# A transformer layer on one Trainium2 core: queries and keys turned by DMA transposes in place of TensorE products

## The chip, the cores and the metric

The kernel runs on one core of a Trainium2 chip. The metric is the device time of one execution in microseconds (us), less is better. Times of the kernel before come from three executions, and the trace from one profiled execution.

## What is computed

Four batches of 1024 tokens of 128 numbers go through two attention layers and a mixture of experts:

```python
x = x + global_latent_attn(rmsnorm(x, norm1_w), ...)   # causal, 16 heads of 8, 4 groups of keys
x = x + local_gqa_attn(rmsnorm(x, norm2_w), ...)       # the same with a window of 32 tokens
x = _layernorm(hidden + x)
x = _layernorm(x + shared_expert(x) + sum of the 2 best of 8 experts)
```

In both attentions queries and keys are projected, rotated (rope) and normalised for each head before the scores are taken:

```python
q, k = (rope(q, BASE), rope(k, BASE))
q, k = (qk_norm(q), qk_norm(k))
scores = jnp.einsum('bhqd,bhkd->bhqk', q, k) / np.sqrt(HD)
```

## The kernel before, in words

Tokens lie in 32 tiles of 128, one token in each partition. The attention phase runs one list of steps for both layers: at most of the steps one slot of scores (1024 columns) is taken on PE (`score`), put through the exponential on ACT, masked on POOL or DVE where needed, and weighed with the values on PE some steps later (`weigh`). There are 320 slots; the first has step -29 and the last step 337. Each engine has its own list of work, in the order of the steps, and waits for the others by semaphores.

Beside the slots the tokens are prepared in 18 chunks, most of them of 4 tiles. The first three, (0,0,0), (0,0,1) and (0,0,2), hold 1, 1 and 2 tiles, so that the first scores can begin early, and (0,0,4) is the first with 4. A chunk's name is layer, batch, first tile. The tables `PREPARE`, `PREPARE_LOCAL`, `PREPARE_SMALL` and `PREPARE_FIRST` give each stage of a chunk its offset from the chunk's first step; the starts follow from the free PSUM banks and the distances in `START_DELAYS`. The stages are: square and sum, invert, scale (POOL), turn the tokens (PE), project (PE, line 1289), rotate (DVE, lines 1072 to 1089), add and square the heads (POOL, 789 and 796), sum and normalise the heads (DVE), and then the stages that the change touches:

- `split_heads` (DVE, lines 1109 to 1117) writes the normalised queries and keys as the sum of two half-precision numbers into the tile `pairs`, 5 blocks of 128 columns for each token tile: 4 of queries, 1 of keys (the high part, line 1114; the rest, line 1116).
- `pair_parts` (POOL, lines 799 to 808) copies the parts once more, so that a block holds all four products' factors: keys crossed (804), queries as they are (807).
- `turn_parts` (PE, lines 1293 to 1307) turns each block of 128x128 by a product with the identity into a PSUM bank: keys first (1300), then the queries of two tiles (1305), and of the other two.
- `move_parts` (DVE, lines 1119 to 1131) copies the turned blocks from PSUM: keys to `ks` or, in the local layer, to `k_rows` (1128), queries to `qs` (1131).
- `spread_keys` (POOL, lines 810 to 827), in the local layer, spreads `k_rows` over the blocks of `kd`.

The first score of a chunk (line 1343) waits until all its parts are out. `warm` (PE, line 1262) puts products with zeros ahead of some stages, by the table `WARM`.

SP's queue carries the loads of the start (lines 2004 to 2009, 704, 707, 711 and 729), the values of each local chunk (`send_values`, line 724: 16 transfers of 4 KB), the tokens for the router (729), and eight transfers of 2112 KB (739) that clear `x_rows` in HBM. These eight are tied to every eighth step from step 7 on and wait until so many slots are scored. After the attention SP loads rows for the experts (752, 1635).

The two clearing constants and the tables in their own words:

```python
CLEAR_ROWS_EVERY = 8
CLEAR_ROWS_AT = {CLEAR_ROWS_EVERY * (e + 1) - 1: e for e in range(EXPERTS)}
WARM = {('turn_parts', 3, 2): (7, 0), ..., ('turn_parts', 17, 2): (3, 0), ..., ('turn_parts', 2, 2): (16, 0), ...}
```

The functions that the change touches:

## Time and profile before

| | us |
|---|---|
| median of 3 executions | 655.46 |
| lowest and highest | 651.77 and 656.43 |
| span of the profiled execution | 654.1 |
| first score of the first chunk, in the trace, at | 19.58 |
| first score of chunk (0,0,4), the first of 4 tiles, at | 60.71 |
| attention done, experts' first products at | 492.92 |

The span runs from the first to the last instruction that the profile records; the median lies 1.4 us above it, and no other time of the profiled execution is given. PE is TensorE's matmul, PEld its weight load, DVE VectorE, ACT ScalarE, POOL GpSimd, SP SyncE; a q behind an engine's name is its sequencer, which issues transfers. In a timeline a row is: start, length, engine, line, operation, what is written and read, shape, count, and in brackets how long the engine was idle before it and for whom it waited.

### The profile page before, as it was taken

Reading aid. Unit: us, or ns where it says so; the run is one execution under the profiler, and the core shown is the slowest. Engines: PE = TensorE matmul, PEld = TensorE weight load, DVE = VectorE, ACT = ScalarE, POOL = GpSimd, SP = SyncE. Lnnn points to the kernel's source line nnn. Section 1 sums busy time; section 2 is a strip of 40 time slices with the busy share of each in tenths; the row PEclk is TensorE's granted clock in tenths of the full one; section 3 lists DMA queues with packets and bytes.
Section 4 is the critical chain, followed back from the end, with each engine's and each line's share of the span. In section 5 each row is a group of like instructions: output and inputs, shape, how many; then the busy total and the mean of one; then the engine's idle time right before and its main releaser. Section 6 shows DMA issues by size and latency. Waiting matters only on the chain.

```text
span 654.1 us, 17223 instructions
## 1 busy us (share of the span) xinstructions
PE 568.0 (87%) x6461; PEld 329.7 (50%) x6461; DVE 472.5 (72%) x1271; ACT 443.2 (68%) x630; POOL 373.8 (57%) x428
## 2 busy tenths in 40 slices
PE   2587999999999898888999898799989999999961
PEld 1133233243444234343434343345779999999850
DVE  3647678768997579978669889468936758644984
ACT  3576888878878887668787665673557864366654
POOL 3458554745546444743163477753587765777571
PEclk9999999899999999999999998899999989999985
DMA  8445302990000000000000011110043141246334
GB/s 237 198 133 167 101 1 70 305 294 5 3 6 3 2 18 6 18 5 19 18 2 4 4 34 44 35 39 11 5 118 86 49 116 39 80 128 174 132 100 129
DMA packets 56545, 48.02 MB, mean 73 GB/s; under 512 B 27376, under 2 KB 53648, under 8 KB 55808
## 3 DMA queue, kind: packets, MB, share of 16 engines
q1 hardware_dynamic: 45408, 35.64, 19.3%
q0 software_dynamic: 4320, 8.99, 4.0%
q10 hardware_dynamic: 6736, 2.30, 1.4%
q8 instruction: 52, 0.85, 0.6%
q14 instruction: 29, 0.24, 0.1%
HBM read 35.30 MB, written 28.92 MB: 98 GB/s over the span
## 4 chain that ended last, share of the span: by engine, by line
PE 43%; DVE 26%; issue 10%; ACT 8%; POOL 8%; DMA 3%; SPq 1%; ACTq 0%; DVEq 0%; POOLq 0%
PE ps_v L1420 11%; PE ps_gu L1908 6%; ACT prob L989 6%; PE ps_s L1370 5%; PE ps_y L1939 4%; PE ps_v L1414 3%; PE ps_gu L1911 2%; PE ps_p L1289 2%; DVE marked L188 2%; DVE prob L1175 2%; DVE sums L1137 2%; POOL prob L875 2%; PE ps_p L1262 1%; DVE local_inverse L1159 1%; DMA chosen_y<-y_rows 1%
## 5 line engine op out<-in xcount | busy, mean ns | idle before, releaser
L989 ACT ACTIVATE prob<-ps_s 128x1024 f32<-128x1024 f32 x320 | 308.4, 1024 | 87.8 <-PE ps_s L1370 63.3
L1420 PE MATMUL ps_v<-prob,va 128*32 128x512 f32 x1152 | 154.6, 616 | 5.7 <-POOL prob L875 5.7
L1370 PE MATMUL ps_s<-qs,ks 32*128 32x512 f16 x576 | 99.7, 392 | 24.2 <-ACT prob L989 17.0
L1370 PEld LDWEIGHTS ps_s<-qs,ks 32*128 32x128 f16 x576 | 24.6, 91 | 135.0 <-ACT prob L989 95.2
L1663 POOL DMA_INDIRECT y_rows<-y,to_row x71 | 69.2, 975 | 25.3 <-issue 18.0
L875 POOL TENSOR_SCALAR_AFFINE_SELECT prob<-prob 128x1024 f32<-128x1024 f32 x64 | 68.7, 1093 | 21.0 <-ACT prob L989 20.7
L1908 PE MATMUL ps_gu<-rows_t,expert_weights 128*128 128x128 f32 x568 | 70.8, 279 | 0.3 <-ACT expert_weights L1723 0.3
L1908 PEld LDWEIGHTS ps_gu<-rows_t,expert_weights 128*128 128x128 f32 x568 | 67.7, 196 | 0.5 <-issue 0.5
L1700 ACT ACTIVATE gated<-ps_gu 128x512 f32<-128x512 f32 x46 | 27.3, 596 | 52.7 <-PE ps_gu L1908 34.8
L1939 PE MATMUL ps_y<-weights,hidden_t 128*128 (+1 forms) x364 | 50.6, 284 | 6.6 <-DVE hidden_t L1802 6.5
L1802 DVE TENSOR_TENSOR hidden_t<-ps_gu,gated 128x512 f32<-128x512 f32 x46 | 31.7, 689 | 33.2 <-ACT gated L1700 33.1
L804 POOL COPY pairs<-pairs 128x128 f16<-128x128 f16 (+2 forms) x36 | 10.5, 322 | 74.8 <-DVE pairs L1116 74.7
L1159 DVE RECIPROCAL local_inverse<-ps_v 128x128 f32<-128x128 f32 x30 | 28.6, 954 | 30.4 <-PE ps_v L1414 30.2
L1939 PEld LDWEIGHTS ps_y<-weights,hidden_t 128*128 128x128 f32 x364 | 46.3, 198 | 8.1 <-issue 4.3
L789 POOL TENSOR_TENSOR roped<-roped,tsin 128x640 f32<-128x640 f32 (+2 forms) x18 | 28.2, 1568 | 33.6 <-DVE tsin L1077 33.6
L1420 PEld LDWEIGHTS ps_v<-prob,va 128*32 128x32 f32 x1152 | 25.4, 110 | 39.0 <-issue 29.5
L1723 ACT ACTIVATE expert_weights<-weights 128x512 f32 x72 | 41.4, 628 | 2.1 <-issue 2.0
L910 POOL DMA_INDIRECT x_rows<-marked,index x34 | 35.9, 1057 | 9.3 <-issue 8.5
L1175 DVE TENSOR_TENSOR prob<-prob,band 128x1024 f32<-128x1024 f32 x28 | 36.2, 1294 | 1.4 <-ACT prob L989 1.4
L1137 DVE STREAM_TRANSPOSE sums<-ps_v 128x512 f32<-128x512 f32 x32 | 22.8, 713 | 19.9 <-PE ps_v L1420 19.9
L1262 PE MATMUL ps_p<-ident_half,zeros 128*128 128x512 f16 x132 | 35.0, 400 | 1.9 <-DVE qs L1131 1.6
L781 POOL TENSOR_TENSOR xn<-marked,rstd 128x512 f32<-128x512 f32 (+2 forms) x18 | 18.0, 998 | 32.0 <-DVE rstd L1032 32.0
(236 smaller groups left out, 1031.5 us busy)
## 6 DMA issues: line engine op xcount, KB each, us to landing
x_rows<-in_blank SPq DMA_DIRECT2D x8, 2112.0 KB, 13.2
rows<-x_rows SPq DMA_DIRECT2D x72, 66.0 KB
chosen_y<-y_rows SPq DMA_DIRECT2D x8, 512.0 KB, 5.1
weights<-in_weights SPq DMA_DIRECT2D x1, 3456.0 KB, 13.5
vd<-v_rows SPq DMA_DIRECT2D x128, 4.0 KB
out<-result ACTq DMA_DIRECT2D x8, 256.0 KB, 2.3
marked<-in_hidden SPq DMA_DIRECT2D x3, 512.0 KB, 5.7
r_in<-in_hidden SPq DMA_DIRECT2D x6, 256.0 KB, 2.8
```

Source lines behind the costliest of these rows:

```text
L875: pool.affine_select(out=probs_at(n, 0, SLOT_COLS), in_=probs_at(n, 0, SLOT_COLS), compare_op=ALU.is_ge, fill=0.0, base=0, pattern=[[0, SL ...
L910: pool.indirect_dma_start(st["x_rows"], bass.IndirectOffsetOnAxis(ap=st["index"][:, t, n:n + 1], axis=0), st["marked"][:, t, :], None).the ...
L989: act.activation(probs_at(n, 0, SLOT_COLS), scores_at(n, 0, SLOT_COLS), ACT.Exp, scale=HD ** -0.5 / GAIN ** 2).then_inc(exped, 1)
L1137: dve.transpose(sums[:].rearrange("p r b v -> p (r b v)"), sums_bank(q).rearrange("p r q -> p (r q)")).then_inc(sums_turned, 1)
L1175: dve.tensor_tensor(probs_at(n, 0, SLOT_COLS), probs_at(n, 0, SLOT_COLS), band[:], ALU.mult).then_inc(banded, 1)
L1262: pe.matmul(to, st["zeros"][:], ident_half[:].unsqueeze(1).to_broadcast([P, REP, P]), start=bank is not None, stop=bank is not None)
L1370: last = pe.matmul(scores_at(n, j * BANK, BANK).rearrange("p (r q) -> p r q", r=REP), ks[b % QUERY_BATCHES][rows, kt * P:(kt + 1) * P], qs ...
L1420: last = pe.matmul(bank[g * VW:(g + 1) * VW, :, :], va[b % VALUE_BATCHES][:, kt, g, :], probs_at(n + g // 2, g % 2 * BANK, BANK).rearrange ...
L1663: pool.indirect_dma_start(y_rows, bass.IndirectOffsetOnAxis(ap=to_row[:, m, t:t + 1], axis=0), y[m][:, t, :], None).then_inc(y_sent[sent_o ...
L1723: act.activation(expert_weights[m % 2][:, t, :], weights[:, bass.ds(e, 2 * FF)], ACT.Copy).then_inc(weights_copied, 1)
L1908: last = pe.matmul(to[:, t * P:(t + 1) * P], expert_weights[m % 2][:, t, f * P:(f + 1) * P], rows_t[m % 2][:, t, :], start=True, stop=True)
L1939: last = pe.matmul(y_to[:, t, :], hidden_t[n % 2][:, f, t, :], of, start=f == 0, stop=f == 1)
```

## The change

`turn_parts` and `move_parts` are gone. In their place the new stage `land_parts` on SP issues two transposing transfers for each chunk, from SBUF to SBUF: keys as soon as POOL has crossed them, then the queries. `pairs` is split into `key_parts` and `query_parts`; `split_heads` now does keys and queries one after the other, four instructions for two, and waits until the last chunk's two transfers have landed, since both tiles have one buffer. The first score of a chunk waits for both landings, `spread_keys` for that of the keys. The layouts of `qs`, `ks` and `k_rows` follow the transfer's output. `parts_landed` in the tables has no function: it only says by which step a chunk must be ready. The three `WARM` entries of `turn_parts` (7, 3 and 16 products) are gone with it. The eight clearing transfers now follow the queries' transfer of chunks 4 to 11. All starts and slots keep their steps.

```diff
-TURNED = REP + 1
-TURNS = 3
...
-PREPARE_SMALL = [(1, 'square'), (1, 'sum'), (1, 'invert'), (1, 'refine'), (2, 'scale'), (3, 'turn_tokens'), (3, 'move_tokens'), (4, 'project', 0), (4, 'rotate', 0), (5, 'add'), (5, 'square_heads'), (6, 'sum_heads'), (6, 'invert_heads'), (7, 'normalise'), (7, 'split_heads'), (8, 'pair_parts'), (9, 'turn_parts', 2), (9, 'move_parts', 2), (10, 'turn_parts', 0), (10, 'move_parts', 0)]
+PREPARE_SMALL = [(1, 'square'), (1, 'sum'), (1, 'invert'), (1, 'refine'), (2, 'scale'), (3, 'turn_tokens'), (3, 'move_tokens'), (4, 'project', 0), (4, 'rotate', 0), (5, 'add'), (5, 'square_heads'), (6, 'sum_heads'), (6, 'invert_heads'), (7, 'normalise'), (7, 'split_heads'), (8, 'pair_parts'), (8, 'land_parts'), (10, 'parts_landed')]
...
-CLEAR_ROWS_EVERY = 8
+CLEAR_ROWS_AFTER = range(4, 4 + EXPERTS)
-CLEAR_ROWS_AT = {CLEAR_ROWS_EVERY * (e + 1) - 1: e for e in range(EXPERTS)}
...
-    SUM, SPLITS, PAIRINGS = 6, PARTS, 3
+    SUM, SPLITS, PAIRINGS = 6, 2 * PARTS, 3
...
-        v_rows, k_rows = sb("v_rows", [P, CT, KV]), sb("k_rows", [P, CN], F16)
-        pairs = sb("pairs", [P, CT, TURNED, GROUPS, QUARTERS, HD], F16)
+        v_rows, k_rows = sb("v_rows", [P, CT, KV]), sb("k_rows", [P, CT, P], F16)
+        query_parts = sb("query_parts", [P, CT, REP, GROUPS, QUARTERS, HD], F16)
+        key_parts = sb("key_parts", [P, CT, GROUPS, QUARTERS, HD], F16)
...
-            def attend(s):
-                if s in CLEAR_ROWS_AT:
-                    e = CLEAR_ROWS_AT[s]
-                    sp.wait_ge(scored, CLEAR_ROWS_EVERY * (e + 1))
+            def land_parts(chunk, k):
+
+                layer, b, c = chunk
+                n = size_of(chunk)
+                tiles = slice(c, c + n)
+                sp.wait_ge(paired, PAIRINGS * k + PARTS)
+                if b >= QUERY_BATCHES and not layer:
+                    sp.wait_ge(scored, batch_scored(b - QUERY_BATCHES))
+                if layer:
+                    after(sp, keys_out, GROUPS * local_number[chunk])
+                keys = key_parts[:, 0:n].rearrange("p t g i d -> p (t g i d)")
+                sp.dma_start(k_rows[:] if layer else ks[b % QUERY_BATCHES][:, tiles, :], keys, transpose=True
+                             ).then_inc(keys_landed, 16)
+                sp.wait_ge(paired, PAIRINGS * (k + 1))
+                queries = query_parts[:, 0:n].rearrange("p t r g i d -> p (t r g i d)")
+                sp.dma_start(qs[b % QUERY_BATCHES][:, tiles].rearrange("p t r n -> p (t r) n"), queries, transpose=True
+                             ).then_inc(queries_landed, 16)
+                if k in CLEAR_ROWS_AFTER:
+                    e = CLEAR_ROWS_AFTER.index(k)
                     sp.dma_start(x_blocks[e * CAPACITY:(e + 1) * CAPACITY, :],
                                  blank[e:e + 1, :].to_broadcast([CAPACITY, P * ROW])).then_inc(rows_cleared, 16)
 
...
             def pair_parts(chunk, k):
 
                 n = size_of(chunk)
+                pool.wait_ge(split, SPLITS * k + PARTS)
+                keys = key_parts[:, 0:n].rearrange("p t g i d -> p (t g) i d")
+                for i in range(PARTS):
+                    pool.tensor_copy(keys[:, :, PARTS + i, :], keys[:, :, 1 - i, :]).then_inc(paired, 1)
                 pool.wait_ge(split, SPLITS * (k + 1))
-                for i in range(PARTS):
-                    pool.tensor_copy(pairs[:, 0:n, REP, :, PARTS + i, :], pairs[:, 0:n, REP, :, 1 - i, :]
-                                     ).then_inc(paired, 1)
-                to_heads = pairs[:, 0:n, 0:REP].rearrange("p t s g i d -> p t (s g) (i d)")
-                pool.tensor_copy(to_heads[:, :, :, PARTS * HD:], to_heads[:, :, :, 0:PARTS * HD]).then_inc(paired, 1)
+                queries = query_parts[:, 0:n].rearrange("p t r g i d -> p (t r g) (i d)")
+                pool.tensor_copy(queries[:, :, PARTS * HD:], queries[:, :, 0:PARTS * HD]).then_inc(paired, 1)
                 issued(paired, PAIRINGS * (k + 1))
 
             def spread_keys(chunk, k):
 
                 _, b, c = chunk
-                pool.wait_ge(parts_out, turn_value(k, TURNS - 1))
+                pool.wait_ge(keys_landed, 16 * (k + 1))
...
             def split_heads(chunk, k):
 
+                n = size_of(chunk)
                 dve.wait_ge(norm, norm_value(k, "normed"))
-                after(dve, turned, turns_before(k))
-                of, cols = slice(0, size_of(chunk) * QK // HD), slice(0, size_of(chunk) * QK)
-                dve.tensor_copy(by_head[:, of, 0, :], heads(sqh[:, cols])).then_inc(split, 1)
-                dve.wait_ge(split, SPLITS * k + 1)
-                dve.tensor_tensor(by_head[:, of, 1, :], heads(sqh[:, cols]), by_head[:, of, 0, :], ALU.subtract
-                                  ).then_inc(split, 1)
-
-            def move_parts(chunk, k, j):
-                layer, b, c = chunk
-                dve.wait_ge(turned, turn_value(k, j))
-                if b >= QUERY_BATCHES and not layer:
-                    dve.wait_ge(scored, batch_scored(b - QUERY_BATCHES))
-                if j == TURNS - 1:
-                    if layer:
-                        after(dve, keys_out, GROUPS * local_number[chunk])
-                    to = k_rows[:] if layer else ks[b % QUERY_BATCHES][:, c * P:(c + size_of(chunk)) * P]
-                    dve.tensor_copy(to, side_keys(chunk)).then_inc(parts_out, 1)
-                    return
-                first, width = (c + 2 * j) * P, min(2, size_of(chunk) - 2 * j) * P
-                dve.tensor_copy(qs[b % QUERY_BATCHES][:, :, first:first + width], side_parts(chunk, j)[:, :, 0:width]).then_inc(parts_out, 1)
+                after(dve, keys_landed, 16 * k)
+                after(dve, queries_landed, 16 * k)
+                normed = sqh[:, 0:n * QK].rearrange("p (t h d) -> p t h d", t=n, d=HD)
+                done = SPLITS * k
+                for parts, of in ((key_parts[:, 0:n], normed[:, :, HEADS:, :]), (query_heads[:, 0:n], normed[:, :, 0:HEADS, :])):
+                    dve.tensor_copy(parts[:, :, :, 0, :], of).then_inc(split, 1)
+                    dve.wait_ge(split, done + 1)
+                    dve.tensor_tensor(parts[:, :, :, 1, :], of, parts[:, :, :, 0, :], ALU.subtract).then_inc(split, 1)
+                    done += PARTS
 
...
-            def turn_parts(chunk, k, j):
-
-                warm("turn_parts", k, j)
-                pe.wait_ge(paired, PAIRINGS * (k + 1))
-                take_side(bank_for[chunk, "turn_parts", j], parts_out, turn_value(k, j))
-                if j == TURNS - 1:
-                    for t in range(size_of(chunk)):
-                        last = pe.transpose(side_keys(chunk)[:, t * P:(t + 1) * P],
-                                            pairs[:, t, REP].rearrange("p g i d -> p (g i d)"), ident_half[:])
-                else:
-                    for t in range(min(2, size_of(chunk) - 2 * j)):
-                        for r in range(REP):
-                            last = pe.transpose(side_parts(chunk, j)[:, r, t * P:(t + 1) * P],
-                                                pairs[:, 2 * j + t, r].rearrange("p g i d -> p (g i d)"), ident_half[:])
-                last.then_inc(turned, 1)
-
...
                 if qt == chunk[2] and (kt == qt and pair == 0 or kt is None):
-                    pe.wait_ge(parts_out, turns_before(chunk_number[chunk] + 1))
+                    pe.wait_ge(queries_landed, 16 * (chunk_number[chunk] + 1))
+                    pe.wait_ge(keys_landed, 16 * (chunk_number[chunk] + 1))
                     if layer:
                         pe.wait_ge(keys_out, GROUPS * (local_number[chunk] + 1))
...
-                                     ks[b % QUERY_BATCHES][rows, kt * P:(kt + 1) * P], qs[b % QUERY_BATCHES][rows, :, qt * P:(qt + 1) * P],
+                                     ks[b % QUERY_BATCHES][rows, kt, :], qs[b % QUERY_BATCHES][rows, qt],
...
-                qs=[both.enter_context(nc.sbuf_tensor(f"qs{b}", [P, REP, S], F16)) for b in range(QUERY_BATCHES)],
-                ks=[both.enter_context(nc.sbuf_tensor(f"ks{b}", [P, S], F16)) for b in range(QUERY_BATCHES)],
+                qs=[both.enter_context(nc.sbuf_tensor(f"qs{b}", [P, TPB, REP, P], F16)) for b in range(QUERY_BATCHES)],
+                ks=[both.enter_context(nc.sbuf_tensor(f"ks{b}", [P, TPB, P], F16)) for b in range(QUERY_BATCHES)],
```

PE at the start of the program, from the first chunk's parts to the third chunk's: before (ps_p is a PSUM bank beside the scores' ps_s, pairs the parts, xn and xt the scaled tokens, wall the projection)

```order
L1300 MATMUL ps_p<-ident_half,pairs 128x128
L1305 MATMUL ps_p<-ident_half,pairs 128x128 x4
L1370 MATMUL ps_s<-qs,ks 128x512 x2
L1276 MATMUL ps_p<-ident,xn 128x128 x2
L1370 MATMUL ps_s<-qs,ks 128x512 x2
L1300 MATMUL ps_p<-ident_half,pairs 128x128
L1289 MATMUL ps_p<-wall,xt 128x192 x2
L1305 MATMUL ps_p<-ident_half,pairs 128x128 x4
L1370 MATMUL ps_s<-qs,ks 128x512 x4
```

and now the same place, where a line number is that of the changed kernel:

```order
L1344 MATMUL ps_s<-qs,ks 128x512 x2
L1266 MATMUL ps_p<-ident,xn 128x128 x2
L1344 MATMUL ps_s<-qs,ks 128x512 x2
L1279 MATMUL ps_p<-wall,xt 128x192 x2
L1344 MATMUL ps_s<-qs,ks 128x512 x4
```

The products with `pairs` are gone; the rest keeps its order, so the third chunk's tokens (L1266) and projection (L1279) still stand behind the first chunk's scores.

SP at the start, before:

```order
L707 DMA ids<-in_ids 128x32
L711 DMA x_rows<-in_blank 16x8448
L729 DMA r_in<-in_hidden 128x4x128
L739 DMA x_rows<-in_blank 32x2x8448 x3
L724 DMA vd<-v_rows 32x4x8 x16
```

and now:

```order
L690 DMA ids<-in_ids 128x32
L694 DMA x_rows<-in_blank 16x8448
L712 DMA r_in<-in_hidden 128x4x128
L729 DMA_TRANSPOSE ks<-key_parts 128x1x128
L733 DMA_TRANSPOSE qs<-query_parts 128x4x128
L729 DMA_TRANSPOSE ks<-key_parts 128x1x128
L733 DMA_TRANSPOSE qs<-query_parts 128x4x128
L729 DMA_TRANSPOSE ks<-key_parts 128x2x128
L733 DMA_TRANSPOSE qs<-query_parts 128x8x128
L729 DMA_TRANSPOSE ks<-key_parts 128x4x128
L733 DMA_TRANSPOSE qs<-query_parts 128x16x128
```

The transfers of the first four chunks stand on SP's queue directly behind the loads of the start, and the clearing transfers come after the fifth chunk.

## Rows read from the trace of the kernel before

**Rows 1.** Busy time of each engine, part 1 of the page.

```profile
PE 568.0 (87%) x6461; PEld 329.7 (50%) x6461; DVE 472.5 (72%) x1271; ACT 443.2 (68%) x630; POOL 373.8 (57%) x428
```

**Rows 2.** Windows, 65 to 455 us: the sum and mean of four stretches.

```profile
sum 390.00, PE 354.46 PEld 151.07 DVE 303.83 ACT 293.16 POOL 206.86; mean PE 88.61 PEld 37.77 DVE 75.96 ACT 73.29 POOL 51.72
```

**Rows 3.** Chain that ended last, in order of time: start, us, what.

```profile
92.37 0.55 PE ps_p L1305 x8
...
474.89 0.61 PE ps_p L1305 x8
```

**Rows 4.** Timeline of the start: first scores of chunks, and what gates them.

```profile
15.74 0.29 PE L1300 MATMUL ps_p<-ident_half,pairs 128*128 128x128 f16 x1 [1.47 <-POOL pairs L807]
...
19.58 0.61 PE L1370 MATMUL ps_s<-qs,ks 32*128 32x512 f16 x2 [3.12 <-DVE qs L1131]
...
26.45 0.61 PE L1370 MATMUL ps_s<-qs,ks 32*128 32x512 f16 x4 [0.52 <-DVE qs L1131]
...
33.41 0.61 POOL L807 COPY pairs<-pairs 128x512 f16<-128x512 f16 x1
...
38.15 0.39 PE L1370 MATMUL ps_s<-qs,ks 32*128 32x512 f16 x2 [0.79 <-DVE qs L1131]
...
52.55 3.75 POOL L842 TENSOR_SCALAR_AFFINE_SELECT half_band<-half_band 32x64 f16<-32x64 f16 x8
...
57.93 0.40 PE L1300 MATMUL ps_p<-ident_half,pairs 128*128 128x128 f16 x4 [1.09 <-POOL pairs L807]
...
60.71 0.39 PE L1370 MATMUL ps_s<-qs,ks 32*128 32x512 f16 x2 [0.17 <-DVE qs L1131]
```

**Rows 5.** Timeline of SP's queue: start, us of issuing, transfers.

```profile
9.18 1.86 SPq L707 DMA_DIRECT2D weights<-in_weights  x1
...
13.71 0.57 SPq L729 DMA_DIRECT2D r_in<-in_hidden  x1
...
461.59 10.48 SPq L724 DMA_DIRECT2D vd<-v_rows  x16
```

**Rows 6.** Transfers of SP's queue: KB each, us from issue to landing.

```profile
w_router<-in_w_router SPq DMA_DIRECT2D x1, 4.0 KB, 11.8
...
chosen_y<-y_rows SPq DMA_DIRECT2D x8, 512.0 KB, 5.1
```

**Rows 7.** The tile r_in: landing of its six transfers; the longest is the first.

```profile
DMA to landing us min/median/max: 2.6/2.8/13.7
```

**Rows 8.** DMA in 285 to 303 us: packets, MB, share of 16 engines.

```profile
q1 hardware_dynamic: 2304, 0.07, 6.5%
```

**Rows 9.** Groups by line: busy us, mean ns of one, idle before and releaser.

```profile
L1262 PE MATMUL ps_p<-ident_half,zeros 128*128 128x512 f16 x132 | 35.0, 400 | 1.9 <-DVE qs L1131 1.6 <-DVE k_rows L1128 0.3
...
L1131 DVE COPY qs<-ps_p 128x1024 f16<-128x1024 f16 (+1 forms) x33 | 21.8, 664 | 6.1 <-PE ps_p L1305 6.0
...
L1305 PE MATMUL ps_p<-ident_half,pairs 128*128 128x128 f16 x256 | 20.3, 223 | 2.3 <-DVE va L1089 1.3 <-DVE k_rows L1128 0.8 <-DVE ks L1128 0.2
...
L1300 PE MATMUL ps_p<-ident_half,pairs 128*128 128x128 f16 x64 | 6.8, 224 | 3.6 <-POOL pairs L807 3.6
...
L1128 DVE COPY ks<-ps_p 128x512 f16<-128x512 f16 (+2 forms) x10 | 3.6, 361 | 8.3 <-PE ps_p L1300 8.3
...
L1128 DVE COPY k_rows<-ps_p 128x512 f16<-128x512 f16 x8 | 3.3, 408 | 0.6 <-PE ps_p L1300 0.6
```

**Rows 10.** The tile pairs: ns min/median/max, first and last start, forms.

```profile
L1114 DVE CAST pairs<-sqh x18: 244/494/495, 14.3 to 468.7; 128x640 f16<-128x640 f32 x15, 128x160 f16<-128x160 f32 x2, 128x320 f16<-128x320 f32 x1
L1116 DVE TENSOR_TENSOR pairs<-sqh,pairs x18: 325/825/827, 14.6 to 469.3; 128x640 f16<-128x640 f32 x15, 128x160 f16<-128x160 f32 x2, 128x320 f16<-128x320 f32 x1
```

**Rows 11.** Timeline of the last chunk's keys, queries and first score.

```profile
470.63 1.03 POOL L807 COPY pairs<-pairs 128x1024 f16<-128x1024 f16 x1
...
474.81 2.60 POOL L824 COPY kd<-k_rows 32x512 f16<-32x512 f16 x4 [0.63 <-DVE k_rows L1128]
...
477.50 0.60 PE L1357 MATMUL ps_s<-folding 128*128 128x128 f16 x4 [0.40 <-issue]
```

36 lines of the change are left out of this document (14 added, 22 removed).

## The prediction

> **What bounds the kernel now.** I read the page's busy shares first, then windows of the attention phase, then the chain that ended last in order of time, and last the timelines of the start and of the last chunk. PE is the fullest engine, 568 of 654.1 us, and DVE and ACT stand at 72% and 68% [rows 1]. From 65 to 455 us, where the slots run, PE is busy 354 of 390 us, DVE 304 and ACT 293 [rows 2]: three engines near their limit that hand the chain to each other, so work taken off PE and DVE there shortens the time by part of its length, not by all. The chain says how large a part it can be: after 65 us it holds 26 pieces of the removed kinds (lines 1300, 1305, 1128, 1131), together 13.3 us, the first and the last of which stand in [rows 3].
>
> The start is another matter. Until about 60 us no engine is full. The first scores of the chunks come when their parts are ready: 19.58, 26.45, 38.15 and 60.71 us [rows 4]. There a chain of latencies sets the time, and the step from "parts paired" to "first score" is a link of it: 15.74 to 19.58 in the first chunk, and 57.93 to 60.71, thus 2.8 us, in the first chunk of 4 tiles [rows 4].
>
> **What is removed.** PE loses 256 + 64 transposes, 20.3 + 6.8 = 27.1 us busy, and DVE 33 + 10 + 8 copies, 21.8 + 3.6 + 3.3 = 28.7 us [rows 9]. PE also loses 26 of the 132 products with zeros, 35.0 x 26/132 = 6.9 us [rows 9]; those only filled waits or held up what stood behind them. Nothing else fills the removed work's places. Of the chain's 13.3 us I count two thirds, 9 us, as gained after 65 us: where DVE gave a piece, another is close behind: in the mean stretch of 97.5 us PE is busy 89, DVE 76 and ACT 73 us [rows 2]. The bounds are 0 and 13.3, with some 2 more if the products with zeros were in the way.
>
> **What DVE gets.** `split_heads` has two instructions more for each of 18 chunks. Their fixed part follows from two shapes: 160 columns take 244 ns and 640 take 494, so 0.16 us are fixed; 325 and 825 give 0.16 as well [rows 10]. That is 18 x 0.32 = 5.8 us on an engine at 78% [rows 2]. Of it I put 1 us on the path; bounds 0 and 5.8. POOL's copies are the same three. The relief after 65 us is thus 9 - 1 = 8 us.
>
> **What a transposing transfer takes.** The trace has none, so it is bounded. From below: 512 KB, the size of a full chunk's queries, land in 5.1 us as an ordinary transfer [rows 6]. From above: the only transfers from SBUF to SBUF are those of `vd`, in pieces of 32 bytes: 2304 packets take 6.5% of 16 engines in 18 us, or 8.1 ns of one engine each [rows 8]. Turned, 128 rows of 256 bytes become columns, and if each write is a piece of 32 bytes there are 16384 of them: 16384 x 8.1 ns / 16 = 8.3 us, and a small transfer's 2.6 us to land [rows 7] makes 10.9. If each piece pays for its read and its write, it is 2 x 8.3 + 2.6 = 19.2. The far end is issuing: SP takes 10.48 us for 16 `vd` transfers of 4 KB [rows 5], and at that pace 512 KB are 128 x 0.655 = 84 us. I take 10 us for a full chunk's queries with the keys ahead of them and 4.2 us for 128 KB, since `vd` is nearest in kind (SBUF to SBUF, same queue); 5.1, 20 and 84 stay as ends.
>
> The Trainium skill speaks both ways here. "Vector Engine: DVE Perf Modes", section "The three transpose paths", gives 1309 ns for one 128x128 block by DMA and 390 ns by TensorE; at 16 blocks one after the other that would be an estimated 20.9 us for the queries. "Advanced Engine Details and Errata", section "X-Bar Transpose (TRN2)", says that transposing transfers are as fast as ordinary ones, which would leave the 5.1 us end. No row of this trace decides between them; the first would end where rival B ends, the second at rival C.
>
> **The start, chunk by chunk.** Transfers of one queue wait their turn: `w_router`, 4 KB, takes 11.8 us to land behind the 3456 KB of weights [rows 5, 6], and the first `r_in`, issued at 13.71, is the longest of its kind with 13.7 us [rows 5, 7], so the queue's backlog ends at 27.4. The first chunk's two transfers (160 KB) are issued near 15.7, behind all of it. They land at 27.4 + 1.6, about 29, where the first score now comes at 19.58: +9.5 us.
> The second chunk's `split_heads` stands behind the landing (one buffer): 29.0, 0.9 for four small DVE instructions, 0.5 on POOL, 4.2 to land, 34.6 against 26.45: +8.
> The third chunk's tokens and projection stand on PE behind the first chunk's scores, so its parts are late by the same 9.5: paired at 33.41 + 0.61 = 34.0 before [rows 4], now at 43.5, and 256 KB take about 6.2 us to land: 49.7 against 38.15, +11.5. (Before, 4.1 us lay between the two, in which PE also ran the 16 products with zeros.)
> The fourth chunk, of 4 tiles, is projected on PE behind that score; its parts are paired at 57.9 + 11.5 = 69.4 and land 10 us later: 79.4 against 60.71, +18.7. POOL's constants (3.75 us at 52.55 [rows 4]), which held the pairing up, can now run in the gap, -1.5. So +17 us at the fourth chunk, with bounds +8 (transfers at 5.1 us, some slack) and +37 (20 us). TensorE runs two score products in 0.61 us at 19.58 and in 0.39 at 38.15 [rows 4]; the longer gaps and the lost 16 products can hold it at the slow pace longer, which I leave in the range as 0 to 3 us.
>
> **The middle.** From the fifth chunk to the last but one the parts are paired 19 or more steps ahead of their first score. A step is about 1.23 us (step -5 at 60.71 and step 334 at 477.50 [rows 4, 11]), so that is 23 us: cover for 10 and even 20 us. `spread_keys` on POOL comes 6 steps, 7 us, after the transfer is issued and needs the keys alone, 4.2 us; at the 20 us rate it would take 7 and begin to hold POOL. The clearing transfers, now behind the queries of chunks 4 to 11, have the 12 and more steps to the next chunk. I count 0.
>
> **The last chunk.** SP issues `vd` until 461.59 + 10.48 = 472.07 [rows 5], so the last keys, paired shortly before 471, go out then and land at 476.3; the spread takes 2.6 us [rows 11], to 478.9. The queries go out near 472.6 and land at 482.6. The last four slots begin at 477.50 [rows 11]: +5.1 us. The PE and DVE work that goes here gives about 2 back: +3, bounds -1 and +13. The experts follow directly and pass it on.
>
> **Sum.** +17 (start) - 8 (middle) + 3 (end) = +12 us on the span of 654.1: 666 us, and with the 1.4 us by which the median of the runs lies above it 667.5. I say 667. By the ends of this mechanism's own costs (landing 8 to 13 us, relief 5 to 12) it is 658 to 677.
>
> **Rivals.**
> B, slow transposes: each piece pays for reading and writing, 20 us for a full chunk. Then the chunks' first scores are late by 12.6, 13.6, 19.7 and 37 us, the end by 13: 654 + 37 + 13 - 8 = 696, and 697 with the runs' distance. For it: `vd` shows that small pieces are paid by the piece. Against it: those have 32 bytes on both sides, here one side has 256. Its far end, issuing at 84 us a chunk, would put over 15 x 60 us on the path, which gives more than 1500 us; 3 in 100 of its chance.
> C, fast transposes: 5.1 us for the queries, as an ordinary transfer. First scores late by 8, 5.5, 7.6 and 9.9 us, the end by 0: 654 + 10 - 8 = 656, with 1.4 657.5. The backlog of 27.4 us stays whatever a transfer costs. For it: 640 KB are little for 16 engines. Against it: no row shows small pieces at that rate.
> D, the relief wins: transfers as in C, the whole 13.3 us of the chain go and 2 us of products with zeros, and POOL's constants and ACT's clearing fill the start, which is then late by 8 only: 654 + 8 - 15 = 647, 648.5 with 1.4. It needs a start under +9 and a relief over 13. For it: PE and DVE lose 34 and 29 us of work, more than twice what the chain shows. Against it: a chain cannot get shorter than its other links.
> That the change doesn't do what it says can be left out: the order shows all products with the parts gone.
>
> **How the numbers follow.** Forecast 0.52, B 0.22, C 0.16, D 0.10. A measurement of this kernel tells about 1% (6.5 us) from no change, as its three runs lie 4.7 us apart. Faster by over 1%: D, 0.10. Within 1% (649 to 662): C and the low edge of the forecast, 0.16 + 0.05 = 0.21. Slower: 0.47 + 0.22 = 0.69. The range leaves out half of B and a part of D: 650 to 695; the forecast's own is 658 to 677.
>
> **What would show it.** In the trace after: first score near 29 and not 19.6 us (if it stays near 20, the queue isn't served in turn, and the start's terms fall); the fourth chunk's first score near 79; full queries landing 8 to 13 us after issue (5: C, 20: B); no wait of PE for landings from 90 to 450 us, and that stretch shorter by 8 us; the last four slots near 477.5 + 12 and waiting for the queries. Wrong it is if the fourth chunk's first score comes before 70 us or if the middle shrinks by more than 13 us.

## The result and the profile after

The changed kernel takes 677.68 us (median of 4 runs, 669.63 to 679.18), the kernel before 655.94 in the runs beside it: a ratio of 1.0298 with a 95% interval of 1.0229 to 1.0367. It is slower by about 20 us (19.5 by the ratio, 21.7 by the medians). The forecast was 667.0 within 650 to 695. The ratios in this document compare undisturbed runs alone and leave out one run of experiment c (681.47 us) and two of n (668.31 and 669.52), while medians and ranges are of all runs. The profiled execution took 677.03 us, with a span of 675.3 against 654.1.

Busy time of each engine, part 1 of the page after, answers to [rows 1]:

```profile
PE 557.3 (83%) x6115; PEld 313.1 (46%) x6115; DVE 456.2 (68%) x1256; ACT 443.1 (66%) x630; POOL 381.1 (56%) x428
```

PE has only 10.7 us less to do than in [rows 1], though 34 us of transposes and products with zeros are gone: what is left takes longer. DVE has 16.3 us less, POOL 7.3 more. The reason for PE's shows in the windows; their columns are busy us and number of instructions of PE, PEld, DVE, ACT and POOL, then the granted clock as a share of 2.4 GHz, the DMA share and GB/s. Before, 60 to 490 us:

```profile
60.00:490.00 430.00, 390.91 (x5104) 179.49 (x5100) 330.86 (x817) 315.72 (x386) 235.63 (x257) 0.98 0.17 46
```

After, the same stretch, and three short ones in it:

```profile
60.00:490.00 430.00, 374.36 (x4480) 155.50 (x4481) 314.62 (x808) 311.44 (x381) 234.30 (x257) 0.95 0.29 73
...
65.40:72.00 6.60, 2.92 (x24) 0.42 (x20) 4.10 (x12) 2.24 (x4) 5.50 (x14) 0.99 0.52 99
72.40:82.50 10.10, 9.64 (x40) 3.58 (x40) 2.12 (x6) 5.82 (x6) 4.71 (x14) 0.50 0.01 2
...
325.00:331.80 6.80, 5.66 (x98) 2.21 (x98) 1.34 (x3) 1.02 (x1) 1.09 (x2) 0.50 0.01 2
```

From 65.4 to 72.0 us PE was busy for 2.9 of 6.6 us, waiting; from 72.4 to 82.5 it was granted 1.2 GHz. By the trace's record of the granted clock such stretches add up to 44 us between 60 and 490 us; before, to 14.

The start, in the timeline after (compare [rows 4, 5]; start, us, engine, line, what, and in brackets the idle time before it and what ended that):

```profile
13.58 0.57 SPq L712 DMA_DIRECT2D r_in<-in_hidden  x1
...
15.40 1.21 SPq L729 DMA_TRANSPOSE ks<-key_parts  x1
16.67 6.39 SPq L733 DMA_TRANSPOSE qs<-query_parts  x1
28.93 0.61 PE L1344 MATMUL ps_s<-qs,ks 32*128 32x512 f16 x2 [14.55 <-DMA qs<-query_parts]
29.00 0.18 DVE L1118 CAST key_parts<-sqh 128x32 f16<-128x32 f32 x1 [8.04 <-DMA qs<-query_parts]
...
33.66 0.61 PE L1344 MATMUL ps_s<-qs,ks 32*128 32x512 f16 x4 [1.28 <-DMA qs<-query_parts]
...
45.78 0.61 PE L1344 MATMUL ps_s<-qs,ks 32*128 32x512 f16 x2 [4.04 <-DMA qs<-query_parts]
...
68.25 1.84 SPq L733 DMA_TRANSPOSE qs<-query_parts  x1
72.60 0.61 PE L1344 MATMUL ps_s<-qs,ks 32*128 32x512 f16 x2 [2.97 <-DMA qs<-query_parts]
```

The first scores of the four chunks come 9.4, 7.2, 7.6 and 11.9 us later than in [rows 4]. PE waits for the queries each time, and DVE's split for the second chunk waits 8.0 us, since there is one buffer of parts. The transfers themselves are quick, by the groups of DMA issues (transfers, median us from issue to landing):

```profile
qs<-query_parts SPq DMA_TRANSPOSE x18, 4.3
ks<-key_parts SPq DMA_TRANSPOSE x10, 2.4
k_rows<-key_parts SPq DMA_TRANSPOSE x8, 2.4
```

512 KB of queries, turned, land in 4.3 us; ordinary 512 KB took 5.1 [rows 6].

Two more places. Around slot 220, POOL's spreading copies (L824) now stand ahead of the two selects (L875) that PE waits for:

```profile
320.39 3.49 POOL L824 COPY kd<-k_rows 32x512 f16<-32x512 f16 x4 [0.16 <-POOL r_rstd L899]
323.95 2.13 POOL L875 TENSOR_SCALAR_AFFINE_SELECT prob<-prob 128x1024 f32<-128x1024 f32 x2
...
326.14 1.93 PE L1394 MATMUL ps_v<-prob,va 128*32 128x512 f32 x8 [4.43 <-POOL prob L875]
```

And the last chunk (compare [rows 11]):

```profile
480.54 10.62 SPq L707 DMA_DIRECT2D vd<-v_rows  x16
...
491.26 1.24 SPq L729 DMA_TRANSPOSE k_rows<-key_parts  x1
492.55 1.99 SPq L733 DMA_TRANSPOSE qs<-query_parts  x1
493.77 2.60 POOL L824 COPY kd<-k_rows 32x512 f16<-32x512 f16 x4 [0.80 <-DMA k_rows<-key_parts]
...
496.90 1.04 PE L1332 MATMUL ps_s<-folding 128*128 128x128 f16 x4 [3.30 <-DMA qs<-query_parts]
```

The keys go out 0.1 us behind `vd`, the queries land 4.3 us after their issue, and PE then takes 1.04 us for what took 0.60 in [rows 11], at the lower clock.

**Where the time goes.** The attention has 320 slots, each with one exponential of 128x1024 on ACT, in the same order in all kernels here. How much later slot n's exponential starts than in the kernel before, read from the 320 rows of ACT in each profiled execution (before: slot 0 at 20.2, slot 319 at 484.0 us), is the ruler for everything below. The letters are those of the experiments. Each row is one execution, not a median: f2 and e are the slowest of their six, c is the fastest.

```
slot                    0     6    21    27    50    80   120   130   160   210   230   260   300   315   319   span
changed kernel       +9.3  +7.9 +12.8 +15.2 +15.2 +15.1 +13.8 +15.3 +14.5 +13.2 +18.7 +18.7 +19.2 +19.1 +22.1  +21.2
f2  loads late       -0.3  -0.5  +4.1  +6.4  +6.4  +9.4  +8.1  +9.3  +8.5  +7.3 +12.9 +12.9 +13.3 +13.3 +16.4  +16.8
e   transposes kept  +8.7  +7.1 +10.3 +12.0 +13.7 +12.8 +13.3 +13.6 +12.9 +12.8 +14.9 +15.0 +16.4 +15.6 +18.4  +24.0
c   first 4 by PE    +0.1  +0.4  +0.2  +0.2  +0.2  -1.1  -2.4  -2.7  -4.1  -2.7  +3.2  +8.1  +7.5  +7.4  +8.1  +13.3
h   c, transp. kept  +0.1  -0.4  -0.0  -0.0  -0.0  -0.9  -0.6  +4.2  +3.5  +3.7  +5.8  +8.2  +9.7  +9.2  +9.9   +8.6
n   middle alone     +0.2  +0.5  +0.3  +0.3  +0.3  -1.5  -2.8  -3.2  -3.8  +0.5  +3.4  +4.5  +4.3  +4.1  +5.1   +6.2
b   all by PE        +0.2  +0.5  +0.3  +0.3  +0.3  +0.5  +0.8  +6.9  +8.5  +8.8  +9.0  +9.1 +10.6 +10.7 +11.6   +9.9
j   b, old clearing  +0.0  +0.6  +0.4  +0.4  +0.4  +0.6  +0.9  +1.0  +1.2  +1.5  +1.7  +1.7  +3.3  +3.8  +4.7   +1.5
k   old clearing     +9.2  +7.7 +12.6 +15.1 +15.1 +22.0 +20.7 +21.9 +21.1 +19.8 +25.4 +25.4 +25.8 +25.7 +28.7  +26.5
```

In the changed kernel the start costs 15.2 us (all of it by slot 27), the stretch to slot 210 gives 2.0 back, the one from 210 to 230 takes 5.5, the end 3.0. In c and e another 5.2 and 5.6 us come after slot 319; experiment h comes back to them.

### The profile page after: what moved, and what is told of

It reads as the page before. It is cut to its first block, busy times and chain, and to the rows that moved or that the text cites. A ratio compares the mean times of both kernels' runs of the same rounds, so it can differ in the third digit from the quotient of the medians.

```text
span 675.3 us, 16505 instructions
## 1 busy us (share of the span) xinstructions
PE 557.3 (83%) x6115; PEld 313.1 (46%) x6115; DVE 456.2 (68%) x1256; ACT 443.1 (66%) x630; POOL 381.1 (56%) x428
## 4 chain that ended last, share of the span: by engine, by line
PE 39%; DVE 25%; issue 10%; ACT 9%; POOL 7%; DMA 6%; SPq 2%; ACTq 0%; DVEq 0%; POOLq 0%
PE ps_v L1394 9%; ACT prob L989 7%; PE ps_gu L1882 6%; PE ps_s L1344 5%; PE ps_y L1913 4%; DMA qs<-query_parts 4%; PE ps_v L1388 3%; PE ps_gu L1885 2%; PE ps_p L1279 2%; DVE prob L1165 2%; DVE local_inverse L1149 2%; DVE marked L185 2%; PE ps_s L1336 2%; SPq L707 1%; DMA chosen_y<-y_rows 1%
## 5 line engine op out<-in xcount | busy, mean ns | idle before, releaser
L989 ACT ACTIVATE prob<-ps_s 128x1024 f32<-128x1024 f32 x320 | 308.3, 1024 | 111.2 <-PE ps_s L1344 82.5
L1394 PE MATMUL ps_v<-prob,va 128*32 128x512 f32 x1152 | 160.3, 640 | 13.9 <-POOL prob L875 12.4
L1344 PE MATMUL ps_s<-qs,ks 32*128 32x512 f16 x576 | 102.0, 402 | 49.9 <-ACT prob L989 23.1
L875 POOL TENSOR_SCALAR_AFFINE_SELECT prob<-prob 128x1024 f32<-128x1024 f32 x64 | 69.0, 1096 | 25.1 <-ACT prob L989 24.6
L1882 PEld LDWEIGHTS ps_gu<-rows_t,expert_weights 128*128 128x128 f32 x568 | 66.3, 192 | 0.4 <-issue 0.4
L804 POOL COPY key_parts<-key_parts 128x128 f16<-128x128 f16 (+2 forms) x36 | 16.7, 491 | 72.0 <-DVE key_parts L1120 72.0
L1913 PE MATMUL ps_y<-weights,hidden_t 128*128 (+1 forms) x364 | 49.2, 278 | 6.7 <-DVE hidden_t L1776 6.6
L788 POOL TENSOR_TENSOR roped<-roped,tsin 128x640 f32<-128x640 f32 (+2 forms) x18 | 26.8, 1486 | 36.0 <-DVE tsin L1077 35.6
L1279 PE MATMUL ps_p<-wall,xt 128*128 128x192 f32 x128 | 31.8, 374 | 3.1 <-DVE v_rows L1083 1.7
```

The source lines that it names most:

```text
L875: pool.affine_select(out=probs_at(n, 0, SLOT_COLS), in_=probs_at(n, 0, SLOT_COLS), compare_op=ALU.is_ge, fill=0.0, base=0, pattern=[[0, SL ...
L989: act.activation(probs_at(n, 0, SLOT_COLS), scores_at(n, 0, SLOT_COLS), ACT.Exp, scale=HD ** -0.5 / GAIN ** 2).then_inc(exped, 1)
L1279: last = pe.matmul(side_projected(chunk, h)[:, t, 0:PROJ], xt[:, at_col:at_col + P], st["wall"][chunk[0]][:], start=True, stop=True)
L1344: last = pe.matmul(scores_at(n, j * BANK, BANK).rearrange("p (r q) -> p r q", r=REP), ks[b % QUERY_BATCHES][rows, kt, :], qs[b % QUERY_BAT ...
L1394: last = pe.matmul(bank[g * VW:(g + 1) * VW, :, :], va[b % VALUE_BATCHES][:, kt, g, :], probs_at(n + g // 2, g % 2 * BANK, BANK).rearrange ...
L1882: last = pe.matmul(to[:, t * P:(t + 1) * P], expert_weights[m % 2][:, t, f * P:(f + 1) * P], rows_t[m % 2][:, t, :], start=True, stop=True)
```

## The experiments

The ratios are to the kernel before, in the same runs, each with its 95% interval; the changed kernel stands at 1.0298.

**a: the spreading copies at their old step.**

```
-PREPARE_LOCAL = [... (24.0, 'land_parts'), (30, 'spread_keys'), (31, 'parts_landed')]
+PREPARE_LOCAL = [... (24.0, 'land_parts'), (32, 'spread_keys'), (33, 'parts_landed')]
```

> The changed kernel with one number of the second layer's table put back: spread_keys at offset 32 and not 30 (the landing mark at 33). In the changed kernel's trace POOL runs the four spreading copies (3.49 us at 320.39) ahead of the two selects of line 875 (323.95), TensorE waits 4.43 us for the selects at 326.14, and the slots from 220 on are 6.6 us later than before against 12.5 up to slot 219. Order theory: the copies again stand behind the selects, the jump at slots 219 to 221 is gone, and the time falls by 5 to 7 us, to 671 to 673. Clock theory (the stretch at the lower granted clock from 325 to 332 us is the cause, and the order on POOL only its neighbour): the jump stays or moves elsewhere and the time falls by less than 2 us. Landing theory (the copies wait for the keys' transfer, issued at 314.26): two steps more change nothing at slot 220, same time.

Measured: 676.78 us, 1.0315 (1.0270 to 1.0360). The order is back and PE waits less at that place, in the timeline of a:

```profile
321.46 3.12 POOL L875 TENSOR_SCALAR_AFFINE_SELECT prob<-prob 128x1024 f32<-128x1024 f32 x2
324.63 1.08 PE L1394 MATMUL ps_v<-prob,va 128*32 128x512 f32 x4 [1.66 <-POOL prob L875]
```

The step from slot 210 to 230 is +2.8 in place of +5.5, but between slots 190 and 200 a new +2.3 has come, where the granted clock falls to 1.2 GHz for 3.4 us at 285.8 and again at 299.5. The order theory was right on the wait and wrong on the time: a wait of 2.8 us less gave nothing.

The run shows one thing more. Up to 131 us its engines do the same instructions in the same order as in the changed kernel. But here PE was granted 1.2 GHz for 6.8 us from 118.6, and in the changed kernel it was not. The windows of a, and then those of the changed kernel at the same slots:

```profile
100.00:118.60 18.60, 14.98 (x106) 4.50 (x102) 15.22 (x39) 16.35 (x24) 11.54 (x13) 1.00 0.66 185
118.60:125.40 6.80, 6.79 (x28) 2.13 (x28) 4.38 (x13) 3.27 (x5) 2.05 (x2) 0.50 0.82 248
```

```profile
101.00:119.70 18.70, 15.10 (x110) 4.49 (x102) 15.32 (x39) 16.45 (x24) 11.63 (x13) 1.00 0.67 188
119.70:126.50 6.80, 6.77 (x50) 2.63 (x54) 5.38 (x15) 5.59 (x8) 2.85 (x4) 1.00 0.82 238
```

From slot 59 to 63, a goes from +14.0 to +15.9 and the changed kernel from +15.1 to +14.0. So with the same program a fall of 6.8 us cost 3.0 us, and where the falls come differs from one execution to the next. Differences of 2 to 3 us between rows of the table that have such a fall between them say nothing about the change by themselves.

**f and f2: SyncE's loads behind the fourth chunk's transfers.** f moves them (batches 2 and 3 of x, the experts' inputs, blank rows, first r_in); f2 also makes POOL's routing constants later, the last two lines.

```
+            def load_rest():
+                for b in range(2, B):
...
+                for name in ("weights", "w_router", "bias", "constants", "ids"):
...
+                load_routed(0)
             def land_parts(chunk, k):
...
+                if k == 3:
+                    load_rest()
-ROUTE_CONSTANTS_AT = -1
+ROUTE_CONSTANTS_AT = 30
```

> The changed kernel with SyncE's ordinary loads that nothing needs early (batches 3 and 4 of x, expert weights, router, bias, constants, ids, blank rows, first r_in) issued behind the fourth chunk's transposing transfers. Queue theory (the first two transposing transfers wait for the loads ahead of them in the same queue; their own cost is 2.4 and 4.3 us): first score at 19 to 22 us and not 28.9, the fourth chunk's at 62 to 67 and not 72.6, the time 6 to 9 us shorter, 669 to 672. Rival (a transposing transfer's own latency sets the start): first score at 26 or later, time within 2 us of the changed kernel's. Second rival (the loads, now later, collide with the middle or hold up the routing): first score early, but the slots from 100 on are no earlier than in the changed kernel.

Measured: 680.25 us, 1.0366 (1.0330 to 1.0402). Slot 0 stood at -0.4, slot 27 at +4.8, and slot 30 at +10.8: POOL waits for `ids`, which I had made late.

> f_loads_late with POOL's routing constants made at step 30 and not -1. In f_loads_late the first score came at 19.8 us as in the kernel before, but at 67.8 us POOL began to wait 11.5 us for ids, which the later loads had made late, and the slots from 28 on lost 8 us by that. Queue theory: slot 0 within 1 us of the kernel before, no such wait, slot 50 at +4 to +8 against the kernel before (the rest of the start is the transfers' own 2 to 4 us a chunk and the lower clock in it), time 669 to 673. Rival (the start's loss is made good only to come back, as the clock falls again wherever TensorE waits): slot 50 at +5 but the end at +18 or more, time 675 or more.

Measured: 669.36 us, 1.0196 (1.0160 to 1.0232), 8.3 us better than the changed kernel by the medians, 6.7 by the ratios. The first transfers, in f2's timeline:

```profile
15.50 1.22 SPq L735 DMA_TRANSPOSE ks<-key_parts  x1
16.76 1.25 SPq L739 DMA_TRANSPOSE qs<-query_parts  x1
19.28 0.61 PE L1351 MATMUL ps_s<-qs,ks 32*128 32x512 f16 x2 [4.80 <-DMA qs<-query_parts]
```

Issued at the same time as in the changed kernel, they land 3.8 us after the first issue and not 13.5; the second is issued in 1.25 us and not in 6.39. The queue theory holds, with 9.6 us at slot 0. What is left at slot 27, +6.4, are the waits for landings that have nothing ahead of them (1.7, 4.3 and 3.0 us of PE for chunks 2 to 4) and 20 us at the lower clock between 35 and 74.

**g: 23 of the 26 dropped products with zeros put back, ahead of scores that wait.**

```
-WARM = {('weigh', 37): (6, 1),
+WARM = {('score', 6): (16, 0), ('score', 20): (7, 0), ('weigh', 37): (6, 1),
```

> The changed kernel with 23 of the 26 dropped products with zeros put back on TensorE, 16 ahead of the third chunk's first score and 7 ahead of the fourth chunk's, where it waits 4.04 and 2.97 us for the queries' landing. Clock theory (with the transposes and these products gone the granted clock falls to its lower level, 1.2 GHz, for 10 us at 72 us, which adds 3.3 us between slots 18 and 27, and more later): the stretch at 72 us is shorter or gone, slots 27 and on are 2 to 4 us earlier, time 673 to 676. Rival (waits, not the clock, set these slots, and the products only stand in the way): slots 6 and 20 as before or later by up to 2 us, time 677 to 680.

Measured: 683.05 us, 1.0407 (1.0363 to 1.0450), longer than its rival's bound. The 16 products ran 5.31 us and not in the 4.04 us of the wait, so slot 6 went to +10.8, and PE was still granted the lower clock from 44 to 48, 61 to 68 and 75 to 82 us. This form of the clock theory fell: products put into a wait did not mend the start.

**c: the first four chunks by TensorE and VectorE.** The old functions come back for some chunks, written for the new layout:

```
+BY_PRODUCTS = {(0, 0, 0), (0, 0, 1), (0, 0, 2), (0, 0, 4)}
             def land_parts(chunk, k):
+                if chunk in BY_PRODUCTS:
+                    if k in CLEAR_ROWS_AFTER:
+                        sp.wait_ge(paired, PAIRINGS * (k + 1))
+                        clear_rows(k)
+                    return
+            def turn_parts(chunk, k, j):
...
+                        last = pe.transpose(side_parts(chunk, j)[:, 0, t * P:(t + 1) * P],
+                                            key_parts[:, t].rearrange("p g i d -> p (g i d)"), ident_half[:])
+            def move_parts(chunk, k, j):
...
+                    dve.tensor_copy(to, side_parts(chunk, j)[:, 0, 0:n * P].rearrange("p (t n) -> p t n", n=P)).then_inc(keys_landed, 16)
```

> The changed kernel with the first four chunks' parts turned by TensorE and copied by VectorE as in the kernel before (with the 23 products with zeros ahead of them); the other 14 chunks by transposing transfers. Theory of the start (the first four chunks lose 15 us, the jump at slot 220 6.6 and the end 3, the relief in the middle gives only 2 to 3 back): slot 27 is within 2 us of the kernel before, the whole is 14 to 16 us shorter than the changed kernel, 661 to 664. Rival of the clock in the middle (most of the relief is eaten because TensorE has less work there whatever the start did): the same start, and slot 219 at or above its time before. Rival of the relief (the late start itself hid the relief): slot 219 is 5 us or more ahead of before and the time is 657 or less.

Measured: 673.15 us, 1.0272 (1.0223 to 1.0321), not the 661 to 664 of the theory. Slot 27 is at +0.2: the start is made good, and the relief shows by itself for the first time, -4.1 at slot 160, with no product of PE waiting for a landing until the last chunk. Then it is lost: +1.2 at 170, +5.9 from 210 to 230, +3.7 from 250 to 260. The last of these is the experiment's own: without the transposes the plan gives a side bank to other stages, and a product with zeros waits for it 2.24 us. Its runs get longer as the granted clock gets lower: 669.2 us at a mean of 0.957, 670.5 at 0.956, 671.6 at 0.952, 674.7 and 678.4 at 0.942, 681.5 at 0.935. That shows that the two go together, not which is the cause.

**b and j: everything by TensorE and VectorE, in the changed kernel's layout.** `BY_PRODUCTS = set(CHUNK_ORDER)`, all 26 products with zeros back; j also puts the eight clearing transfers back to steps 7 to 63.

> The changed kernel's buffers, layouts, split into four instructions, clearing transfers and plan, but with every chunk's parts turned by TensorE and copied by VectorE at the old places, with the 26 products with zeros: no transposing transfer is left. Theory (transfers in place of products are what costs, the new layout and split cost 1 us): 655 to 659 us, slots within 2 us of the kernel before at every place. Rival (the changed layout or the clearing transfers' new places carry part of the loss): 661 us or more.

Measured: 665.95 us, 1.0154 (1.0125 to 1.0182). That is the rival's side (661 or more, by the layout or the clearing transfers' new places); 6 us of it come at one place, in the timeline of b:

```profile
189.10 1.05 PE L1472 MATMUL ps_v<-prob,va 128*32 128x512 f32 x2
192.86 1.06 PE L1472 MATMUL ps_v<-prob,va 128*32 128x512 f32 x6 [2.72 <-issue]
```

PE stops between the second and the third product of one weigh, for which no instruction waits on anything. The windows of b there:

```profile
184.00:188.00 4.00, 3.93 (x105) 1.86 (x106) 3.97 (x8) 2.12 (x3) 1.76 (x2) 1.00 0.96 355
188.00:190.10 2.10, 2.10 (x16) 0.79 (x14) 2.00 (x7) 1.88 (x4) 1.38 (x2) 1.00 0.97 265
190.10:192.90 2.80, 0.08 (x4) 0.04 (x5) 1.94 (x4) 0.36 (x1) 1.95 (x1) 1.00 0.17 14
192.90:196.00 3.10, 3.10 (x14) 0.93 (x14) 0.77 (x2) 1.25 (x2) 0.00 (x0) 0.65 0.11 7
```

The 16 DMA engines are 96% busy, with a clearing transfer and `vd`, up to 190.1 us, and only 17% while PE stands.

> b_allpe (all chunks by TensorE and VectorE in the changed kernel's buffers) with the eight clearing transfers at their old steps 7, 15, ... 63 and not behind the pairing of chunks 4 to 11. b_allpe came out at 666 and not at 655 to 659; 6 of its 10 us arise between slots 120 and 130: TensorE stands 3.63 us from 189.2 us on with nothing to wait for in the middle of one weigh, while a clearing transfer and 14 of vd keep the 16 DMA engines 96% busy (184 to 188 us), and then runs 6.8 us at the lower clock. Theory of the clears (TensorE's instructions come by the same engines and wait behind a clearing transfer): no such stall, slots 130 to 315 at +0.5 to +3, time 656 to 660. Rival (the split into four and the waits of the new layout cost it, and the stall only sits there): the stall moves or stays, 663 or more.

Measured: 659.98 us, 1.0046 (1.0025 to 1.0068), slot 130 at +1.0. Without the clearing transfer there the stall is gone, and with it 6 us (7.1 by the ratios). The theory was that PE's instructions wait behind the transfer, and the record of DMA packets bears it out. Both traces have 52 packets on the queue q8, of the kind "instruction", and the eleventh starts at 186.9 us in j and at 190.6 in b, 3.7 us later, just behind the clearing transfer and inside the stall. By queue from 190.1 to 192.9 in b (packets, MB, share of 16 engines):

```profile
q1 hardware_dynamic: 774, 0.02, 15.2%
q8 instruction: 1, 0.02, 2.2%
```

Whose instructions the packet brought is not recorded. What is left is the price of the layout, the split into four and its waits together: 3.8 us at slot 315, 3.0 by the ratio (1.6 to 4.5 by its interval).

**h and e: transposes kept, results unused.** TensorE makes the transposes and the products with zeros as before and nothing reads them; the parts go by transfer, and `spread_keys` is at its old place. In h the first four chunks go by TensorE and VectorE, in e none.

```
+DEAD = True
             def turn_parts(chunk, k, j):
...
+                else:
+                    take_side(bank, None, 0)
+                    side_free[bank] = None
```

> The kernel c_first4pe (first four chunks by TensorE, 14 by transposing transfers) with TensorE's transposes of the 14 chunks and the 3 products ahead of the last one kept too, their result used by nothing, and spread_keys at its old place; VectorE's copies stay away. c_first4pe was 4 us ahead of the kernel before at slot 160 and 8 us behind it at slot 319, with the lower granted clock in 31 us up to 490, and its runs went from 669 us at a mean clock of 0.957 to 678 at 0.942. Clock theory (TensorE without the transposes falls to 1.2 GHz, and that eats what the relief gives): the lower clock is seen in 15 us or less up to 490, slot 315 is within 2 us of the kernel before or ahead of it, time 654 to 661. Rival (the transfers themselves, by waits or traffic, cost after slot 200, and the clock only follows): clock and time as in c_first4pe or longer by the transposes' 13 us on the path, 670 or more.

Measured: 667.50 us, 1.0139 (1.0083 to 1.0194), between the two expectations. It has the stall of b in small (PE stops for 1.83 us ahead of 190.8, and slots 120 to 130 lose 4.8), loses 4.5 from 210 to 260, and is at the lower clock for 31 us up to 490 (27 from 60 on), not 15 or less: as much as c, so it decides nothing about the clock. It does price the relief. At slot 120, ahead of the stall, j is at +0.9, h at -0.6 and c at -2.4: DVE's copies gone are worth 1.5 us by then, PE's transposes gone 1.8.

And h is 8.7 us shorter than c by the ratios, whose intervals don't touch, though PE has 14 chunks' transposes more to do. In the two traces none of that stands before slot 319 (h +9.9, c +8.1); it comes after it, where c loses another 5.2 us, e 5.6, and h gains 1.3. In c and e PE stops there, as in b, in the middle of one weigh with nothing to wait for. In c:

```profile
495.57 0.44 PE L1466 MATMUL ps_v<-prob,group_ones 128*32 128x64 f32 x23 [1.73 <-issue]
500.36 0.34 PE L1466 MATMUL ps_p<-prob,vd 128*32 128x64 f32 x14 [1.83 <-issue]
```

In e the stops are 1.34 and 2.47 us. They are 3.6 and 3.8 of the 5.2 and 5.6 us, while SP's queue carries the experts' rows. The longest such stop there is 1.0 us in the changed kernel and 0.9 in h. What sets their place and length is not shown.

> The changed kernel with all of TensorE's transposes and the 26 products with zeros kept, their result used by nothing (every chunk's parts still go by transposing transfer; spread_keys at its old place). Clock theory: the stretches at the lower clock between 60 and 490 us (44 us in the changed kernel, 14 before) go back to 25 us or less, the start keeps its queue wait (slot 0 +9, slot 27 +12 to 15), and the whole is 668 to 673 us. Rival (TensorE's relief was worth 9 us or so and is now taken back, the clock is no matter): 682 or more.

Measured: 675.95 us, 1.0293 (1.0260 to 1.0325); stretches at the lower clock 29 us, not 44. Neither expectation was met: 25 us or less and 668 to 673 us for the clock, 682 or more for its rival. Put back, 34 us of PE's work do not make the changed kernel slower: e is 3.7 us ahead of it at slot 319 and loses that behind it, by the stops above. The windows of e against those after: PE busy 388.60 and 374.36 us.

```profile
60.00:490.00 430.00, 388.60 (x4787) 171.87 (x4780) 317.64 (x804) 310.12 (x378) 234.38 (x251) 0.97 0.29 73
```

**k: the clearing transfers alone at their old steps.**

```
+            def attend(s):
+                if s in CLEAR_ROWS_AT:
+                    sp.wait_ge(scored, CLEAR_ROWS_EVERY * (e + 1))
+                    sp.dma_start(x_blocks[...], blank[...]).then_inc(rows_cleared, 16)
```

> The changed kernel with nothing altered but the eight clearing transfers, back at their old steps 7 to 63. Its trace shows no stall of TensorE without a wait, so by the theory that only the stall makes the clears matter the time stays within 2 us of 677.7. Rival (the clearing transfers delay the transposing ones and values near them, or, at their old places in the full stretch of the start, the fourth and fifth chunks' parts): the former would make it 3 us or more faster, the latter slot 27 to 50 later by 2 us or more and the time 680 or more.

Measured: 683.16 us, 1.0402 (1.0372 to 1.0433), so the theory was wrong and the rival's direction right. The loss is at slot 70 to 80, 8 us where the changed kernel loses 1, in its timeline:

```profile
128.26 0.62 SPq L702 DMA_DIRECT2D x_rows<-in_blank  x1
128.93 1.27 SPq L738 DMA_TRANSPOSE k_rows<-key_parts  x1
130.24 7.26 SPq L742 DMA_TRANSPOSE qs<-query_parts  x1
...
138.46 2.60 POOL L833 COPY kd<-k_rows 32x512 f16<-32x512 f16 x4 [7.84 <-DMA k_rows<-key_parts]
```

One clearing transfer ahead of the keys holds POOL for 7.84 us. The move of the clearing transfers, part of the change, is worth 5.5 us to it by the medians, 6.8 by the ratios; it is needed only because the parts travel by the same queue.

**m and n: transfers in the middle alone.** First four chunks and last by TensorE, 13 by transfers, `spread_keys` at its old offset; m with the clearing transfers at their old steps, n with them behind the chunks and one product with zeros moved to the other side bank (`('weigh', 135): (1, 1)` to `(1, 0)`).

> Transposing transfers in the middle alone: the first four chunks and the last by TensorE and VectorE, the 13 between by transfers, clearing transfers at their old steps, spread_keys at its old offset, the 26 products with zeros. If the relief of the middle (4 us by slot 160 in c_first4pe) holds once start, end and both side effects are away: slot 160 at -3 to -5, slot 315 at -1 to -5 and the time 650 to 656, the first version at or below the kernel before. Clock theory (in c_first4pe TensorE fell to 1.2 GHz at 286, 306, 364, 399 and 426 us, and slot 315 stood at +7.4): the falls stay, slot 315 at +2 to +7, time 658 to 664. Rival of the transfers' own cost (waits on landings in the middle): PE or POOL waits for DMA there add up to 2 us or more.

Measured: 670.43 us, 1.0203 (1.0155 to 1.0251): k's loss again (POOL waits 6.1 us, and slots 70 to 80 lose 4.7) and c's at slot 260.

> m_mid with two side effects of its own taken out: the clearing transfers stay behind chunks 4 to 11, as in the changed kernel (at their old steps they stood ahead of the fifth and sixth chunk's keys, POOL waited 6.1 us for those in m_mid and slot 80 lost 4.7 us), and the one product with zeros ahead of weigh 135 goes to the other side bank (without the transposes the plan gave its bank to the routing's ranks, TensorE waited 2.24 us for VectorE there, and slot 260 lost 4.7 us with the clock's fall). So: first four chunks and last by TensorE, 13 by transfers, spread_keys at its old offset. If the relief of the middle holds: slot 160 at -3 to -4, slot 315 at -4 to +2 and the time 652 to 659. Clock theory (TensorE, with less to do, falls to 1.2 GHz at other places in their stead): slot 160 the same, but slot 315 at +3 to +7 and the time 660 to 667, at a lower granted clock for 30 us or more before 490.

Measured: 662.69 us, 1.0067 (1.0025 to 1.0108), runs from 657.07 (clock 0.967) to 669.52 (0.957). Slot 160 is at -3.8, 5.0 ahead of j, which differs in the middle's 13 chunks, the steps of the clearing transfers and the bank of that one product; by slot 230 n is 1.7 behind j, and by slot 315 the two are level (+4.1 and +3.8). By the ratios too, 1.0067 and 1.0046 with overlapping intervals, no gain is left. That is what the clock theory expected, with 31 us at the lower clock before 490. The windows of n where the lead is lost:

```profile
262.00:282.60 20.60, 16.57 (x259) 7.05 (x260) 19.27 (x49) 14.03 (x19) 12.50 (x14) 1.00 0.13 29
282.60:292.80 10.20, 10.16 (x109) 6.08 (x111) 3.79 (x12) 5.01 (x5) 4.38 (x3) 0.50 0.33 56
...
309.90:316.70 6.80, 6.00 (x99) 2.24 (x100) 4.06 (x6) 1.55 (x2) 3.17 (x5) 0.50 0.01 2
```

The kernel before, where PE has the transposes too, at the same slots:

```profile
262.00:282.60 20.60, 18.16 (x288) 8.80 (x280) 19.06 (x47) 14.66 (x19) 11.23 (x11) 1.00 0.05 15
282.60:292.80 10.20, 8.56 (x144) 5.07 (x145) 7.12 (x21) 6.62 (x8) 7.43 (x7) 1.00 0.04 3
```

In the 20.6 us ahead of n's first fall PE is busy for 80% and DVE for 94%; before, it is 88% and 93%, and no fall comes. No version with transfers beats the kernel before.

## Why the prediction was right in sign and 10.7 us short

677.68 us lies inside 650 to 695, but 0.7 above the 658 to 677 of the forecast's own mechanism: the wider range held because it made room for slow transposes, and they did not come. On the span the forecast was +12 and the profiled execution has +21.2.

**The backlog of SP's queue: right.** First score forecast near 29, seen at 28.93; f2 takes the loads away and gets 19.28.

**What a transposing transfer takes: mis-sized.** I took 10 us for a full chunk's queries and 4.2 for 128 KB; they land in 4.3 and 2.4. It is the end of rival C. "Advanced Engine Details and Errata" of the Trainium skill, section "X-Bar Transpose (TRN2)", says that transposing transfers are as fast as ordinary ones, and this trace agrees (4.3 us turned, 5.1 ordinary). The 1309 ns a block of "VectorE: DVE Perf Modes" of the Trainium skill, section "The three transpose paths", are not the pace of blocks in one transfer: here 16 blocks of 128x128 land in 4.3 us, 0.27 us each. That is most of why the fourth chunk's first score came at 72.6 and not 79: +11.9 in place of +17.

**The clock in the start: left in the range as 0 to 3 us, measured 3.3.** From the fourth chunk's first score to slot 27 the shift grows from +11.9 to +15.2, in the 10 us at 1.2 GHz at 72 us. With it the start's sum is 15 where 17 was forecast: two errors that nearly cancel, which is luck.

**The middle: the step that failed.** Forecast -8; it was -2.0 from slot 50 to 210, then +5.9 to slot 315, thus +4. Where nothing else disturbs it, the relief comes at the pace that was counted: n and j put it at 5.0 us by slot 160, for 8 of the 13 chunks, where 9 us for 14 were forecast. The failed step is that two thirds of the chain's 13.3 us would be kept to the end. By slot 315 n is level with j, so nothing is kept. Among what takes it is PE's clock: 1.2 GHz for 44 us between 60 and 490 us in the changed kernel, 31 in c and n, 29 in e, 17 in j and 14 before. A fall of 6.8 us cost 3.0 us with the same program (a). In the changed kernel the slots lose 1.1 us over the fall of 6.8 us at 137 (slots 70 to 80) and 1.5 over that of 3.4 us at 205 (slots 120 to 130), each the relief of about two chunks. That PE's removed work was worth nothing in sum is shown by e (put back, no slower). That taking the work away brings the falls is supported by e, by the runs of c and by n's windows, but h keeps the work and has 27 us of them all the same (7 behind its stall), so how the loss is shared between the clock and the waits stays open. The other mis-sized term is DVE's: the layout and the split in four with its waits cost 3 to 3.8 us (j), and 1 was counted. The transfers' cover in the middle was right: no product of PE waits for a landing there, in the changed kernel or in c, and POOL once, 0.4 us.

**The spreading copies: not seen.** I gave `spread_keys` no cost because its keys land in time. They do; but the table moves it ahead of the selects. It costs PE 4.43 us of wait, of which a took 2.8 away, without a gain in time.

**The end: +3 forecast, +3.0 measured** (slots 315 to 319), and that is luck. The forecast was +5.1 for the late queries less 2 of relief. But the last four slots' first product came 19.4 us later than before (496.90 against 477.50), and slot 315 already stood at +19.1: the wait for the queries, less the work taken away, put in 0.3 us. In c the same wait, 3.6 us, ends at +0.7, no more than j's +0.9 without any transfer. The rest goes with the clock: these slots lose 2.8 to 3.1 us in the changed kernel, e and f2, where 1.2 GHz was granted within them, and 0.7 in c and h, where it was not.

**The rivals.** B's 20 us transfers did not come. C had the transfer's price right and its time, 657.5, wrong by 20 us, because it kept the relief of 8 us. D needed a relief over 13.

## What to carry to other kernels

Work taken off an engine pays only if the time that it frees is not lost elsewhere: here 34 us of TensorE's work put back (e) made the kernel no slower. Before a step is moved to a DMA queue, read what that queue holds at each of its times: here 7 to 8 us of 20 came from bulk loads ahead of two small transfers, and clearing transfers ahead of the keys would have cost 5.5 more. A control that undoes only the central idea and keeps the rest (b, j) is worth its run first: it showed 3 us that belonged to the layout, and one stall that no reading of the diff would find.

## What was not expected of the hardware

- Issuing waits for the queue: the same transfer of 128 KB is issued in 1.25 us with nothing ahead and in 6.39 with the loads ahead; 512 KB in 1.9 and, behind clearing transfers, in 7.26.
- PE can stop in straight code with nothing to wait for: 2.7 us in b, just after the 16 DMA engines had been 96% busy with other transfers and with an instruction packet 3.7 us later than in j, and then it gets 1.2 GHz for 6.8 us; 1.8 us in h, and twice 1.3 to 2.5 us at the end of the attention in c and e.
- The same program, with PE 81% busy in the 18.6 us before, was granted 2.4 GHz in one execution and 1.2 in another, at a price of 3.0 us for 6.8 (experiment a).
- POOL's copies of 128x128 took 0.52 us for two behind DVE's work and 1.15 us beside DVE's split of the queries. Before, the pair stood behind the one big split. The Trainium skill, "Advanced Engine Details and Errata", section "VectorE Performance Modes", says that VectorE's second SBUF port is shared with GpSimd, and that GpSimd's instructions and VectorE's two-port ones block each other. The rows below agree in so far as the pair is slower beside the split; no row names a port.

Two rows of j, where POOL came late to the pair, and one of the changed kernel, where it came early:

```profile
180.93 0.52 POOL L846 COPY key_parts<-key_parts 128x128 f16<-128x128 f16 x2
181.40 1.03 POOL L849 COPY query_parts<-query_parts 128x1024 f16<-128x1024 f16 x1
```

```profile
313.09 1.15 POOL L804 COPY key_parts<-key_parts 128x128 f16<-128x128 f16 x2 [7.29 <-DVE key_parts L1120]
```
